# Shared expert blocks worked in half blocks, with gate and up products moved ahead of the last output products

## The edit

On TensorE, the second output products of a block (p = 1) now come after the gate and up products of the next block's first half, and the first output products after the gate and up products of its own second half. On VectorE the loop goes over half blocks: product and halves first, then `accumulate` of the block before (at p = 0), then one piece of the routing, then one group of marks. The inversion of the list starts at block 3 and not 4. GpSimd's fetches of rows, ten at once before, wait from the fourth on for the gate products of half blocks 17 to 23, one each.

```diff
--- before.py
+++ after.py
@@ -2366,8 +2366,10 @@
         NPAIR = TT // BT
         GN = 8
         NGROUP = 2 * TT // GN
-        PICK1, PICK2, PLACE, SPLIT, INVERT = 0, 1, 2, 3, 4
+        PICK1, PICK2, SHARE, START, PLACE, SPLIT = range(6)
+        INVERT = 3
         INVERTED = INVERT + NGROUP // 2
+        OWNER = 2 * INVERTED
         MAGIC = 12582912.0
         wflat = w[:].rearrange("p s a n -> p (s a n)").bitcast(FR)
         gated, hid = k.sb("gated", [P, 2, CH]), k.sb("hid", [P, 2, CH])
@@ -2530,6 +2532,9 @@
             pool.wait_ge(x_out[1], 16)
             pool.wait_ge(indexed, 1)
             for i in range(NX):
+
+                if i > 2:
+                    pool.wait_ge(g_ready, FIRST - NX + i)
                 fetch(i)
             for i in range(NTILE):
 
@@ -2569,36 +2574,32 @@
                     last = pe.transpose(pt[:, c % 2, tt], lt[:, c % 2, tt * P:(tt + 1) * P], ident[0:NE, 0:NE])
                 last.then_inc(t_ready, 1)
 
-            def shared_hidden(c, u0, buf, at, between=None):
+            def shared_hidden(c, p, u, at):
 
                 tok = bass.ds(c * BLOCK, BLOCK)
-                for p in range(2):
-                    u = u0 + p
-                    if p == 1 and between:
-                        between()
-                    for dst, first_, free, ready in ((pg, G0, gated_done, g_ready), (pu, U0, hid_done, u_ready)):
-
-                        pe.wait_ge(free, u + 1)
-                        for f in range(2):
-                            lo = at + first_ + (2 * p + f) * P
-                            la, lb = ([wflat[:, lo + part * EW + n * D:lo + part * EW + n * D + P] for n in range(KH)] for part in range(2))
-                            last = mm3(pe, dst[:, (buf + p) % 2, f * BLOCK:(f + 1) * BLOCK], la, lb, halves(xa, tok), halves(xb, tok))
-                        last.then_inc(ready, 1)
-
-            def shared_down(u0, buf, at):
-                for p in range(2):
-                    u = u0 + p
-
-                    pe.wait_ge(b_done, u + 1)
+                for dst, first_, free, ready in ((pg, G0, gated_done, g_ready), (pu, U0, hid_done, u_ready)):
+
+                    pe.wait_ge(free, u + 1)
                     for f in range(2):
-                        da, db = (ends(at, part, 2 * p + f) for part in range(2))
-                        for tt in range(BT):
-                            cols = slice(f * BLOCK + tt * P, f * BLOCK + (tt + 1) * P)
-                            for n, (x, y) in enumerate(((ha, da), (ha, db), (hb, da))):
-                                last = pe.matmul(py[:, tt, 0:H], x[:, (buf + p) % 2, cols], y, start=(p == 0 and f == 0 and n == 0),
-                                                 stop=(p == 1 and f == 1 and n == 2))
-                            if p == 1 and f == 1:
-                                last.then_inc(y_ready, 1)
+                        lo = at + first_ + (2 * p + f) * P
+                        la, lb = ([wflat[:, lo + part * EW + n * D:lo + part * EW + n * D + P] for n in range(KH)] for part in range(2))
+                        last = mm3(pe, dst[:, u % 2, f * BLOCK:(f + 1) * BLOCK], la, lb, halves(xa, tok), halves(xb, tok))
+                    last.then_inc(ready, 1)
+
+            def shared_down(c, p, u, at):
+
+                if p == 0:
+                    pe.wait_ge(acc_done, BT * c + BT)
+                pe.wait_ge(b_done, u + 1)
+                for f in range(2):
+                    da, db = (ends(at, part, 2 * p + f) for part in range(2))
+                    for tt in range(BT):
+                        cols = slice(f * BLOCK + tt * P, f * BLOCK + (tt + 1) * P)
+                        for n, (x, y) in enumerate(((ha, da), (ha, db), (hb, da))):
+                            last = pe.matmul(py[:, tt, 0:H], x[:, u % 2, cols], y, start=(p == 0 and f == 0 and n == 0),
+                                             stop=(p == 1 and f == 1 and n == 2))
+                        if p == 1 and f == 1:
+                            last.then_inc(y_ready, 1)
 
             def count():
 
@@ -2671,15 +2672,21 @@
 
             pe.wait_ge(experts_in, 32)
             for c in range(SH1):
-                if c == PLACE:
+                if 2 * c == START + 1:
                     count()
-                for g in groups_of(c - 1):
+                inverse_groups = groups_of(c - 1)
+                shared_hidden(c, 0, 2 * c, 0)
+                if c:
+                    shared_down(c - 1, 1, 2 * c - 1, 0)
+                for g in inverse_groups[0:1]:
                     invert(g)
-                shared_hidden(c, 2 * c, 0, 0)
+                shared_hidden(c, 1, 2 * c + 1, 0)
                 if c == 0:
                     pe.wait_ge(t_done, NCH)
-                pe.wait_ge(acc_done, BT * c + BT)
-                shared_down(2 * c, 0, 0)
+                shared_down(c, 0, 2 * c, 0)
+                for g in inverse_groups[1:2]:
+                    invert(g)
+            shared_down(SH1 - 1, 1, FIRST - 1, 0)
             pe.wait_ge(routed, 2)
             turn(0, 0, 0)
             turn(1, 1, 0)
@@ -2711,13 +2718,18 @@
                 tiles(NX * r, r, NX)
             at = tiles(NX * ROUNDS, ROUNDS, NX)
             pe.wait_ge(w_ready, NE + 2)
-            shared_hidden(SH1, SECOND, SECOND % 2, WS, lambda: down(LAST, LAST % 2, at))
-            pe.wait_ge(y_taken, NTILE + 2)
-            shared_down(SECOND, SECOND % 2, WS)
-            with pe.Fori(1, SH2) as c:
-                shared_hidden(SH1 + c, SECOND + 2 * c, SECOND % 2, WS)
-                pe.wait_ge(acc_done, BT * (SH1 + c) + BT)
-                shared_down(SECOND + 2 * c, SECOND % 2, WS)
+            for c in range(SH2):
+                u = SECOND + 2 * c
+                shared_hidden(SH1 + c, 0, u, WS)
+                if c == 0:
+                    down(LAST, LAST % 2, at)
+                else:
+                    shared_down(SH1 + c - 1, 1, u - 1, WS)
+                shared_hidden(SH1 + c, 1, u + 1, WS)
+                if c == 0:
+                    pe.wait_ge(y_taken, NTILE + 2)
+                shared_down(SH1 + c, 0, u, WS)
+            shared_down(SHARED - 1, 1, SECOND + 2 * SH2 - 1, WS)
 
         @block.scalar
         def _(act):
@@ -2996,33 +3008,32 @@
             dve.tensor_copy(upperF[:], upper[:]).then_inc(cast_done, 1)
             dve.tensor_copy(onesF[:], ones[:]).then_inc(cast_done, 1)
             scores()
-            for c in range(SH1):
-                part = groups_of(c)
-                if c == PICK2:
+            for u in range(FIRST):
+                c, p = divmod(u, 2)
+                shared_hidden(u, p)
+                if p == 0 and c:
+                    if c - 1 == ASIDE:
+                        dve.wait_ge(x_out[1], 16)
+                    accumulate(BT * (c - 1), c - 1, early if c - 1 < ASIDE else acc)
+                if u == PICK1:
+                    first_choice()
+                if u == PICK2:
                     second_choice()
-                if c == PLACE:
+                if u == SHARE:
+                    shares()
+                if u == START:
                     starts()
-                if c == SPLIT:
+                if u == PLACE:
+                    places()
+                if u == SPLIT:
                     tiles_and_lanes()
-                if part:
-                    mark(part[0])
-                shared_hidden(2 * c, 0)
-                if c == PICK1:
-                    first_choice()
-                if c == PICK2:
-                    shares()
-                if c == PLACE:
-                    places()
-                if c == SPLIT:
+                if u == OWNER:
                     experts_of_tiles()
-                if part:
-                    mark(part[1])
-                shared_hidden(2 * c + 1, 1)
-                if c == ASIDE:
-                    dve.wait_ge(x_out[1], 16)
-                accumulate(BT * c, c, early if c < ASIDE else acc)
-                if c == INVERTED:
+                for g in groups_of(c)[p:p + 1]:
+                    mark(g)
+                if u == 2 * INVERTED + 1:
                     index()
+            accumulate(BT * (SH1 - 1), SH1 - 1, acc)
             take(0, 0)
             take(1, 1)
             product(FIRST, 0)
```

## The program it belongs to

```python
# x: 4 x 1024 tokens of H = 256; E = 8 experts, K = 2 per token, D = 512
scores = softmax(x @ gate_w)
topk_w, topk_idx = top_k(scores, K)
topk_w = topk_w / (sum(topk_w) + 1e-20)
for e in range(E):
    hid = silu(x @ w_gate[e]) * (x @ w_up[e])
    y = y + w_per_expert[:, e:e + 1] * (hid @ w_down[e])
shared = silu(x @ ws_gate) * (x @ ws_up) @ ws_down
x = layernorm(x + y + shared)
```

## The kernel as it stood

| what | before |
| --- | --- |
| time, median of 3 runs | 3077.74 us (3074.71 to 3079.04) |
| profiled execution: time, span | 3069.23 us, 3067.5 us |
| TensorE (PE) busy | 2766.0 us, 90% |
| VectorE (DVE) busy | 2051.0 us, 67% |
| ScalarE (ACT) busy | 1414.2 us, 46% |
| GpSimd (POOL) busy | 966.6 us, 32% |
| mean granted TensorE clock | 0.954 |

### Its profile

One profiled execution on the slowest core, in us unless ns is written; L12 is line 12 of the kernel. 1 busy time (PEld: TensorE's weight loads), 2 busy tenths in 40 slices (PEclk: granted clock), 3 DMA queues, 4 the chain that ended last, 5 costly groups with the idle time before them and its releaser, 6 DMA issues. The chain is left out here.

```text
span 3067.5 us, 42743 instructions
## 1 busy us (share of the span) xinstructions
PE 2766.0 (90%) x14144; PEld 1789.4 (58%) x14145; DVE 2051.0 (67%) x3049; ACT 1414.2 (46%) x2550; POOL 966.6 (32%) x986
## 2 busy tenths in 40 slices
PE   7989999999999799999998999659999578999994
PEld 6754445455555345555554555446666458888883
DVE  4568777777777388878877887446655756333336
ACT  2215666666666544444444445324444323233334
POOL 5467530000000054444435554460100510243422
PEclk9979999999999899999999999869999789999997
DMA  6988985454441255555554542265654432313335
GB/s 224 316 243 273 241 218 72 57 69 61 65 64 27 48 124 153 155 160 160 146 169 123 143 129 87 98 140 102 108 98 78 130 138 65 117 53 135 140 117 167
DMA packets 245934, 399.99 MB, mean 130 GB/s; under 512 B 37584, under 2 KB 147768, under 8 KB 244472
## 3 DMA queue, kind: packets, MB, share of 16 engines
q1 hardware_dynamic: 177684, 251.20, 31.1%
q10 hardware_dynamic: 49299, 82.70, 12.7%
q0 software_dynamic: 18768, 63.79, 6.6%
HBM read 231.46 MB, written 166.14 MB: 130 GB/s over the span
## 5 line engine op out<-in xcount | busy, mean ns | idle before, releaser
L655 DVE TENSOR_REDUCE an_m<-an_psm 128x1 f32<-128x1024 f32 x512 | 604.4, 1220 | 162.9 <-PE an_psm L579 162.2
L635 ACT ACTIVATE an_probs<-an_pst 128x512 f32<-128x512 f32 x1024 | 533.9, 603 | 307.3 <-PE an_pst L606 305.8
L1408 ACT ACTIVATE wj_probs<-wj_pst 128x512 f32<-128x512 f32 x512 | 298.1, 596 | 349.9 <-PE wj_pst L1250 340.7
L1125 POOL TENSOR_TENSOR wj_sums<-wj_sums,wj_probs 128x512 f32<-128x512 f32 x192 | 267.1, 1391 | 315.0 <-ACT wj_probs L1408 311.7
L1439 DVE TENSOR_REDUCE wj_m<-wj_pm 128x1 f32<-128x512 f32 x512 | 324.1, 680 | 18.2 <-PE wj_pm L1225 17.8
L579 PE MATMUL an_psm<-an_ks,an_qs 127*128 127x512 f32 x768 | 262.8, 423 | 4.3 <-DVE an_m L655 4.3
L606 PE MATMUL an_pst<-an_qs,an_ks 128*128 128x512 f32 x768 | 251.8, 406 | 3.5 <-ACT an_probs L635 3.3
L1239 PE MATMUL wj_pacc<-wj_probs,wj_vs 128*64 128x512 f32 x1024 | 250.0, 609 | 2.8 <-ACT wj_probs L1408 2.8
L579 PEld LDWEIGHTS an_psm<-an_ks,an_qs 127*128 127x128 f32 x768 | 130.1, 189 | 176.0 <-issue 142.8
L591 PE MATMUL an_pacc<-an_probs,an_vs 128*32 128x512 f32 x1536 | 205.2, 606 | 9.1 <-ACT an_probs L635 8.2
L1250 PE MATMUL wj_pst<-wj_qs,wj_ks 128*128 128x512 f32 x512 | 204.0, 398 | 0.0
(11 more groups left out here) (434 smaller groups left out, 5980.9 us busy)
## 6 DMA issues: line engine op xcount, KB each, us to landing
ew_w<-scr_ws SPq DMA_DIRECT2D x10, 3072.0 KB, 14.3
scr_ws<-wide_pair POOLq DMA_DIRECT2D x27, 1024.0 KB, 5.4
an_qs<-scr_q SPq DMA_DIRECT2D x48, 256.0 KB, 11.7
an_ks<-scr_k SPq DMA_DIRECT2D x48, 256.0 KB, 13.4
ac_qs<-scr_xq ACTq DMA_DIRECT2D x48, 256.0 KB, 5.5
wj_qs<-scr_mq ACTq DMA_DIRECT2D x18, 512.0 KB, 5.0
wj_ks<-scr_mk ACTq DMA_DIRECT2D x18, 512.0 KB, 6.0
scr_xs<-x_acc SPq DMA_DIRECT2D x2, 4128.0 KB, 16.1
```

Of the source, the lines that this page charges most:

```text
L635: act.activation(probs[:, s % 2, j], pst[:, (GH * s + j) % RING], ACT.Exp, scale=HD ** -0.5).then_inc(exp_done, 1)
L655: dve.tensor_reduce(m1[:, hq, col:col + 1], psm[:, n % 2], AX.XY, ALU.max).then_inc(mx_done, 1)
L1125: eng.tensor_tensor(sums[:, x % CPB, j], earlier, probs[:, s % RING, j], ALU.add).then_inc(sum_done[j], 1)
L1408: act.activation(probs[:, x % RING, j], pst[:, j], ACT.Exp, scale=BHD ** -0.5).then_inc(exp_done, 1)
```

## A guess before measuring

TensorE was taken to set the pace, with waits for VectorE's product chain: 22 us saved in the first shared stage plus 2 us in the last four blocks, 3077.7 - 24 about 3054, shaded to 3056 us, range 3046 to 3067.

## Measured

Faster: a run takes 0.98% less time than it did.

| what | changed kernel |
| --- | --- |
| time, median of 4 runs | 3049.26 us (3045.06 to 3054.77) |
| kernel before in the same comparison, 4 runs | 3078.39 us (3074.71 to 3087.01) |
| ratio, 95% interval | 0.9902 (0.9873 to 0.9932) |
| profiled execution: time, span | 3045.06 us, 3043.3 us |
| TensorE, VectorE busy | 2762.3 us (91%), 2050.9 us (67%) |

The kernel is about 29 us faster, by 21 to 39 us on the interval. No engine has less work; TensorE waits less. First, three windows of the kernel after: the first shared stage (from its first gate product to the first one of the routed tiles), the last four blocks (from the last gate products of the routed tiles to the last output product), and the rest up to the end.

What follows compares the result with a forecast made beforehand.

Steps and rivals of the forecast that it cites:

- the main step: First shared stage: the next gate and up products, 2.88 us, go ahead of the second output products, covering VectorE's roughly 2 us.
- late block: First shared stage: block whose output products came late, where row loads met; earlier index lists were to end that meeting.
- 28 us of that as lost: First shared stage: 135.6 us long against 103.7 us of TensorE work plus inversions, so some 28 us are lost.
- 6 us of them stay: First shared stage: 2 us exposed at its end and 4 us in long-routing half blocks remain, so 22 us saved.
- the one late output group: First shared stage: one output group took 5.46 us for 24 products, which need 2.88 at full clock.
- one routing piece per half block: First shared stage, VectorE: cutting the routing this way spreads its pieces and brings index lists earlier; no separate size given.
- 4 us for half blocks with long pieces of VectorE: First shared stage: 4 us of the lost time stays in the half blocks with long routing pieces.
- The other 2 us that the forecast let stay: End of the first shared stage: 2 us stays exposed.
- 2 us forecast: Last four blocks: TensorE idles about 5 us, VectorE also joins rows there, so 2 us is taken as saved.
- The forecast's way to the other side: VectorE overruns 4.3 us half blocks, blocks stay 11.3 us, exposed outputs add 2 us: about 3080; within 0.2% 0.06, slower 0.04.

## Review

### Why the prediction was right, and where its steps were not

The forecast was 24 us off 3077.7, shaded to 3056 us; 3049.26 us was measured, 29 us under 3078.39. The direction held, and the main step too; three smaller steps did not. That the total came so near is in part luck: of the saving that the sum counts, 5.7 us belonged to a late block of one execution on which the change does not act, and the four runs of the kernel before lie high, as the end of this section shows.

The first shared stage is the twelve shared blocks ahead of the routed tiles. The forecast gave it 135.6 us before (up to its last output product), counted 28 us of that as lost, and let 6 us of them stay, which makes 113.6 us after; 114.6 us was measured. In the windows below, which run on to the first product of the routed tiles, these are 138.1 us before and 117.2 us after.

**The main cause is the order of the products on TensorE.** Before, the second output products of a block waited for the product chain of their own block. Now the next block's first gate and up products, 24 matmuls of 0.12 us, run while VectorE makes that chain of about 2 us. With this order alone in the old kernel, the first shared stage took 113.0 us, against 132.4 us without it; with the old order and everything else of the change, 152.2 us. These are the waits of the output products in the first stage, in the kernel before (a second execution, without the late block told of below) and in the one with the order alone: total us, times, longest. `hb` is the lower half, the end of the product chain, and `ex_early` the sum of the block before.

```profile
PE ex_py L2598 <- DVE ex_hb L2943: 15.4, 12, 3.1
```

```profile
PE ex_py L2594 <- DVE ex_early L2963: 0.6, 1, 0.6
PE ex_py L2594 <- DVE ex_hb L2947: 0.6, 1, 0.6
```

15.4 us of waits became 1.2 us. That is 14.2 of the 19.4 us. The rest, 5.2 us, is about what two more things cost by an estimate from the rows: the clock, some 3 us (next point), and the start of a group behind a wait, 1.70 for 1.44 us, some ten times 0.26 us.

**The clock gave some 3 us, which the forecast had inside its lost 28 us; it spoke of the clock only for the one late output group.** Two of the old waits in the profiled execution were 2.77 and 3.14 us long, and behind them TensorE ran at the lower level of its clock, 1.2 for 2.4 GHz (granted clock 0.50 from 2506.1 to 2508.9 us). The chain of the kernel before, output groups behind a wait of 2.77, 0.60 and 3.14 us:

```profile
2506.14 2.94 PE ex_py L2598 x12
...
2517.08 1.70 PE ex_py L2598 x12
...
2529.35 2.48 PE ex_py L2598 x12
```

The first and the last need 1.2 and 0.8 us more than the one at full clock, and the gate groups that follow another 0.25 and 0.75 us. In the first four blocks of the second execution of the kernel before the granted clock was 0.93; after the change it is 1.00 in the whole stage. The Trainium skill ("TensorE: Matmul & The Clock Gate", "What's actually happening") says that the clock is gated to half after the engine idled and released by work; these rows agree (0.21 us from one matmul to the next behind the waits, 0.12 elsewhere).

**Taken for a gain, and a loss: one routing piece per half block.** The forecast let the split help, without a price of its own, by spreading VectorE's work. What the change does beyond the order costs 4.2 us (117.2 us with the whole change, 113.0 with the order alone), nearly all of it in the blocks in which the list of rows is made: VectorE writes marks, ScalarE names them, TensorE inverts them. The three parts of the stage (blocks 1 to 4, 5 to 8, 9 to 12), first with the whole change, then with the order alone. A row gives window, length, busy us (instructions) of TensorE, its weight loads, VectorE, ScalarE and GpSimd, granted clock, DMA share and GB/s.

```profile
2496.30:2531.10 34.80, 34.13 (x279) 33.68 (x280) 30.80 (x70) 7.73 (x18) 1.31 (x2) 1.00 0.42 123
2531.10:2573.90 42.80, 40.57 (x355) 38.94 (x353) 31.72 (x51) 18.51 (x73) 0.00 (x0) 1.00 0.35 100
2573.90:2613.40 39.50, 37.08 (x307) 36.43 (x304) 21.11 (x44) 5.54 (x10) 9.72 (x10) 1.00 0.17 44
```

```profile
2490.80:2525.50 34.70, 34.07 (x280) 33.60 (x279) 31.45 (x74) 6.49 (x10) 0.40 (x2) 1.00 0.42 124
2525.50:2564.20 38.70, 38.70 (x353) 38.53 (x352) 32.67 (x50) 19.78 (x80) 0.00 (x0) 1.00 0.38 110
2564.20:2603.80 39.60, 37.15 (x308) 36.50 (x305) 19.79 (x41) 5.54 (x10) 9.70 (x10) 1.00 0.17 44
```

It is 42.8 against 38.7 us in the middle, and the rest is equal within 0.1 us. The change puts the marks behind a half block's products on VectorE. ScalarE's next Silu stands behind the naming, the naming behind the marks, and VectorE's next product behind the Silu: a loop of 5.08 or 5.73 us per half block, on which no product of TensorE stands. The forecast did count 4 us for half blocks with long pieces of VectorE. That its size came out is luck: VectorE was busy 31.7 of 42.8 us there, and the order of the instructions on two engines made the loss, not the length of the pieces. With the marks put ahead of the products again, and the inversions at the head of the next block, those blocks took 9.70 us, all TensorE's, and the stage 114.6 us. The Trainium skill (the table at the head of "TensorE: Matmul & The Clock Gate") calls the queues of ScalarE and VectorE strict FIFO. That agrees with the trace after: the Silu of a gate product that ended by 2548.2 us started at 2552.76, behind a naming that began at 2550.87.

The other 2 us that the forecast let stay, for the exposed output products at the stage's end, came out as a wait of 0.6 us.

**Taken for a cost of the row loads, and a chance event: the late block.** The trace of the kernel before had one block of 15.0 us among neighbours of 9.5 while the ten row loads ran, and the forecast put it down to those loads and let their spacing remove it. In another execution of the same kernel, with the ten loads at once, there was no such block (stage 132.4 us), nor in two kernels with the new order and the loads at once (117.2 and 113.0 us); the spacing alone gave 132.4 us and a ratio of 0.9997 (0.9973 to 1.002). The spacing is worth nothing that can be measured here. So of the 20.9 us between the two profiled stages, 5.7 us were this event, and the change itself gave 15.2 us.

**The last four blocks: 2 us forecast, 2 to 4 measured.** From the last gate products of the routed tiles to the end, the kernel before took 86.1 and 85.2 us in two executions, the kernels with the new order 81.9 to 83.2 us. TensorE's wait between the output products is gone here too, and the joining that follows gave little of it back (40.0 to 41.9 us after, 40.3 and 40.8 before).

**The forecast's way to the other side** was that VectorE's pieces overrun the half block, with blocks of 11.3 us as before and about 3080 us in all. In the blocks with marks it nearly came about, at 10.8 us, by way of ScalarE; the blocks behind them went to 8.64 us.

The traced gain of the change is then 15.2 us in the first stage and 2.6 us from there on, 17.8 us against the undisturbed execution of the kernel before. The measured 29 us (21 to 39 us on its interval) lies higher, and the stages that the change touches do not explain the rest. The spread of the runs may: the start of the experts alone moves by 25 us between traces, and the kernel before, which took 3074.71 us or more in the four runs of that comparison, took 3055.1 to 3084.89 us in 27 later ones, with a median of 3065.72. Beside those 27 the kernel with the order alone, at 3045.84 us, is 20 us shorter, and the changed kernel with the ten loads at once, at 3044.09 us, 22 us. The changed kernel itself was not run again beside them, so how much of the 29 us is the change stays open.

### What to carry to other kernels

Where an engine ends each round by waiting for a chain that starts from its own last products, put the next round's first independent work ahead of the wait, if the buffers are there: two buffers of `pg` and `pu` were enough for a whole half block. Work that several engines pass on in turn (marks, naming, inversion) belongs ahead of the main work of the engine that starts it, so that the others never queue behind it; an even spread of busy time does not show this, the chain does. A stall in one trace, without a repetition, is not yet a property of the kernel: look at a second execution before a term of the sum rests on it.

### What the runs showed that was not expected

All three of TensorE, ScalarE and VectorE stood still for 1.2 to 3 us in one execution in the late block, ScalarE's Silu at 2611.27 us for a gate product that was done at about 2608.2, and no such stall shows in the seven other traces of these kernels. From 2611 to 2614 us the DMA queues moved the row loads and no instructions, so a load of instructions does not show as the reason; the cause is open.

What the change does beyond the order of the products (the routing by half blocks, the spaced row loads) costs 4.2 us under the new order and 19.8 us under the old one (152.2 against 132.4 us; there the sum behind the next block's first product is a part of it, and its share was not measured apart). The waits for `hb` in the stage grow from 15.4 to 25.0 us, and behind the longest, of 3.4 to 3.6 us, TensorE runs at the lower level of its clock: 0.90 granted in the first four blocks of that kernel and 0.85 in the next four, and up to 2.93 us for an output group that takes 1.44 at full clock.
